# Gated cross attention with an eight-expert feed-forward layer: batch 1's gate scores from two-part products

### Which function is being tuned?

```python
# x: (2, 512, 128), context: (2, 77, 128), 8 experts, hidden size 256, fp32
def attention(q_in, k_v):
    sim = einsum('bid,bjd->bij', q_in @ Wq + bq, k_v @ Wk + bk) * 128 ** -0.5
    return einsum('bij,bjd->bid', softmax(sim), k_v @ Wv + bv)

def experts(x):
    top, index = top_k(einsum('btd,ed->bte', x, gate_w), 2)
    probs = sum(one_hot(index) * softmax(top)[..., None], axis=-2)   # (b, t, 8)
    h1, h2 = split(einsum('btd,ehd->bteh', x, w12))                  # 256 each
    return sum(probs[..., None] * einsum('bteh,edh->bted', silu(h1) * h2, w3), axis=-2)

x = x + tanh(g_xattn) * attention(layernorm(x), context)
x = x + tanh(g_ffn) * experts(layernorm(x))
```

### Which lines change?

For batch 1 alone. The gate scores are products of the normed token columns in two parts with the gate weights in two parts (`gate_pair`, made by GpSimd at its start), so that `x_gate(1)`, `attend_gate(1)` and VectorE's `gate_scores(1)` go. The attended rows are multiplied behind step 3 instead of step 4, the sums of the exponentials come from a VectorE sum. VectorE norms the tokens (step 6) where ScalarE did; the transposes move from step 11 to step 8, the probabilities' chain to steps 10 to 13. VectorE transposes the probabilities, and four DMAs write them to HBM. The high parts of weights 8 and 9 go from GpSimd to ScalarE, and `power` of batch 1's second norm goes ahead of `w_low(10)`.

```diff
-HIGH_BY_POOL = (0, 5, 6, 7, 8, 9)
+HIGH_BY_POOL = (0, 5, 6, 7)
 # SyncE
-            sp.wait_ge(s_pc, 2)
-            sp.dma_start(scratch, prob_row[:]).then_inc(s_scratch, 16)
+            sp.wait_ge(s_pp, 2)
+            for q in range(4):
+                sp.dma_start(scratch.rearrange("e (i q t) -> q (e i) t", i=T, q=4)[q],
+                             prob_t[q * P // 4:(q + 1) * P // 4]).then_inc(s_scratch, 16)
 # GpSimd
+            gate_w = par_b[:, C_GATE:C_GATE + E]
+            pool.wait_ge(s_par_b, 16)
+            pool.tensor_copy(gate_pair[:, 0], gate_w).then_inc(s_gp, 1)
+            pool.wait_ge(s_gp, 1)
+            pool.tensor_tensor(out=gate_pair[:, 1], in0=gate_w, in1=gate_pair[:, 0], op=ALU.subtract).then_inc(s_gp, 1)
             power(0, 0, slice(0, T))
...
             for h in range(3, 11):
                 if h in HIGH_BY_POOL:
                     w_high(h)
+                if h == 10:
+                    power(3, 3, slice(0, T))
                 w_low(h)
             low_part(0)
             w_low(11)
-            power(3, 3, slice(0, T))
 # ScalarE
-                if s in (9, 10):
-                    act.wait_ge(s_nmr, 1)
-                    for i in range(2 * (s - 9), 2 * (s - 9) + 2):
-                        act.activation(x2_n[:, 1, i], x2[:, 1, i], ACT.Identity, bias=shift_n[:, i:i + 1],
-                                       scale=rstd[:, 3, i:i + 1]).then_inc(s_xn, 1)
+                if s == 9:
+                    x2_high(1, 2, slice(0, TOK))
                 if s == 12:
-                    x2_high(1, 2, slice(0, TOK))
-                if s == 14:
                     gap(1)
-                if s == 17:
-                    prob_columns(1)
 # VectorE
+            def normalise(b, which_tiles):
+                dve.wait_ge(s_rstd, 5 if b else 3 + which_tiles.start // 2)
+                for i in range(which_tiles.start, which_tiles.stop):
+                    dve.tensor_scalar(x2_n[:, b, i], x2[:, b, i], moments[:, B + b, i, 0:1], rstd[:, B + b, i:i + 1],
+                                      ALU.subtract, ALU.mult).then_inc(s_xn, 1)
...
+                if s == 2:
+                    inverses_1()                  # reduce_sum of e_row, then reciprocal
                 if s == 3:
-                    inverses_1()
-                    gate_scores(1)
+                    dve.wait_ge(s_o, 5)           # then residual_tile(1, 0..3)
                 if s == 4:                        # was: residual tiles at 4 and 5, part_stats at 5 and 6
+                    all_noted()                   # then part_stats of the four tiles
                 if s == 5:
                     variances(B + 1, all_tiles)   # was at step 6
...
+                if s == 6:
+                    normalise(1, all_tiles)
+                if s == 9:
+                    x2_low(1, 2, slice(0, TOK))   # was at step 12
+                if s == 11:
+                    best_two(1)                   # was at step 13; places 12, probabilities 13
 # TensorE
+            def gate_scores():
+                for i in range(T):
+                    gate = tiles(ps_gate, 2 * E)[:, i]
+                    cols = slice(i * P, (i + 1) * P)
+                    pe.matmul(gate, x2_hi[:, 1, cols], gate_pair[:].rearrange("p r e -> p (r e)"), start=True, stop=False)
+                    last = pe.matmul(gate[:, 0:E], x2_lo[:, 1, cols], gate_pair[:, 0], start=False, stop=True)
+                return last
...
-            x_gate(1, 0)
             x2_transpose(0, 2)
             x2_transpose(0, 3).then_inc(s_x2t, 1)
-            for i in range(1, T):
-                last = x_gate(1, i)
...
                 if s == 3:
-                    for i in range(T):
-                        last = attend_gate(1, i)
-                if s == 4:
-                    pe.wait_ge(s_sc[1], 1)
                     for i in range(T):
                         last = attend(1, i)
...
-                if s == 11:
+                if s == 8:
                     for i in range(T):
                         last = x2_transpose(1, i)
-                if s == 16:
-                    prob_transposes(1)
+                if s == 10:
+                    pe.wait_ge(s_xlo, 3)
+                    pe.wait_ge(s_gp, 2)
+                    gate_scores().then_inc(s_gsc, 1)
```

More of the change, by code:

```diff
@@ L30 @@
 DX = D + E
-C_SUM, C_VAL, C_VG, DS = 0, 1, 1 + D, DX + 2
+C_SUM, C_VAL, C_VG, DS = 0, 1, 1 + D, DX + 1
 PIECES = (2, 2, 4, 4, 4)
@@ L112, in build @@
         wq_centred = sb("wq_centred", [P, D])
+        gate_pair = sb("gate_pair", [P, 2, E], F32R)
         k_col = sb("k_col", [P, B * J])
@@ L117, in build @@
         v_row = sb("v_row", [J, B, DS])
-        xg = sb("xg", [P, B, T, E])
+        xg = sb("xg", [P, T, E])
         stats = sb("stats", [P, 2 * B, T, 6])
@@ L128, in build @@
         e_row = sb("e_row", [P, B, T, J])
+        e_sum = sb("e_sum", [P, T])
         e_inv = sb("e_inv", [P, B, T])
-        shift_n = sb("shift_n", [P, T])
         e_col = sb("e_col", [J, B, TOK])
@@ L139, in build @@
         p12 = sb("p12", [P, B, T, 2])
-        prob_1 = sb("prob_1", [P, T, E])
+        prob_1 = sb("prob_1", [P, E, T])
+        prob_t = sb("prob_t", [P, P // 4])
         prob_pair = sb("prob_pair", [P, T, P], F32R)
         prob_col = sb("prob_col", [P, TOK], F32R)
-        prob_row = sb("prob_row", [E, TOK])
         prob_row_0 = sb("prob_row_0", [E, TOK])
@@ L168, in build @@
         ps_vc, ps_g = H2[1], Y[1][:, 0:E]
-        ps_xg = [H2[0][:, 0:T * E], PB[1][:, 0:T * E]]
+        ps_xg = H2[0][:, 0:T * E]
         ps_x = [PB[0], Y[1]]
@@ L173, in build @@
         ps_o = [[PB[1], H2[1], H1[0], H1[1]], [Y[1]] * T]
-        ps_og = [Y[b][:, 0:T * (E + 1)].rearrange("p (i n) -> p i n", n=E + 1) for b in range(B)]
+        ps_og = Y[0][:, 0:T * E].rearrange("p (i n) -> p i n", n=E)
         ps_x2 = [[PB[1], PB[1], PB[0], PB[0]], [Y[1]] * T]
-        ps_prob = [Y[0], Y[1]]
+        ps_prob, ps_gate = Y[0], Y[1]
         room = [Y[b][:, 160:] for b in range(B)]
@@ L184, in build @@
         prob_0 = room[0][:, 192:224].rearrange("p (i e) -> p i e", e=E)
-        gap_0, gap_1 = [r[:, 224:228] for r in room]
+        gap_0 = room[0][:, 224:228]
         sc_part = room[0][:, 256:288].rearrange("p (i e) -> p i e", e=E)
@@ L200, in build @@
         s_scratch, s_spread = sem("probs_in_scratch"), [sem(f"probs_spread{q}") for q in range(E // 2)]
-        s_const, s_zeros, s_gates, s_gp = sem("pool_consts"), sem("zeros_ready"), sem("gates_ready"), sem("half_gates_ready")
+        s_const, s_zeros, s_gates, s_gp = sem("pool_consts"), sem("zeros_ready"), sem("gates_ready"), sem("gate_weights_ready")
         s_kps, s_k, s_wqs, s_wq = sem("k_psum"), sem("k_ready"), sem("wq_mean_ready"), sem("wq_centred_ready")
@@ L206, in build @@
         s_centre, s_gps, s_g = sem("centre_ready"), sem("gate_psum"), sem("gate_ready")
-        s_xgps, s_xg = sem("x_gate_psum"), [sem("x_gate_ready0"), sem("x_gate_ready1")]
+        s_xgps, s_xg = sem("x_gate_psum"), sem("x_gate_ready")
         s_stats1, s_var1 = sem("x_stats_ready1"), sem("x_variance_steps1")
-        s_og, s_inv, s_sc = sem("gate_attended_psum"), sem("inverse_sums_ready"), [sem("scores_ready0"), sem("scores_ready1")]
+        s_og, s_inv, s_sc0 = sem("gate_attended_psum"), sem("inverse_sums_ready"), sem("scores_ready0")
         s_chain = sem("vector_chain")
@@ L215, in build @@
         s_et, s_ec, s_o = sem("exp_transposed_psum"), sem("exp_columns_ready"), sem("attended_psum")
-        s_xn, s_nmr = sem("x2_normed_ready"), sem("minus_mean_rstd_ready")
+        s_xn, s_gsc = sem("x2_normed_ready"), sem("gate_scores_psum")
         s_x2t, s_xhi, s_xlo = sem("x2_transposed_psum"), sem("x2_hi_ready"), sem("x2_lo_ready")
@@ L247, in _ @@
                              scratch_0[e:e + n].unsqueeze(0).broadcast_to([P, n, TOK])).then_inc(s_spread_0[q], 16)
-            sp.wait_ge(s_pc, 2)
-            sp.dma_start(scratch, prob_row[:]).then_inc(s_scratch, 16)
-            sp.wait_ge(s_scratch, 16)
-            sp.wait_ge(s_pb1, E - PICKED)
+            sp.wait_ge(s_pp, 2)
+            for q in range(4):
+                sp.dma_start(scratch.rearrange("e (i q t) -> q (e i) t", i=T, q=4)[q],
+                             prob_t[q * P // 4:(q + 1) * P // 4]).then_inc(s_scratch, 16)
+            sp.wait_ge(s_scratch, 16 * 4)
             for q in range(E // 2):
+                if 2 * q + 2 > PICKED:
+                    sp.wait_ge(s_pb1, 2 * q + 2 - PICKED)
                 sp.dma_start(spread_b[:, 2 * q:2 * q + 2],
@@ L375, in gap @@
                 act.activation(half_tanh[:, b], diff[:, b], ACT.Tanh, scale=-0.5).then_inc(s_gap, 1)
-                act.wait_ge(s_gp, 2)
+                act.wait_ge(s_gp, 4)
                 act.wait_ge(s_gap, b + 1)
@@ L380, in gap @@
                                    scale=half_gate[:, 1 - r:2 - r]).then_inc(s_p12, 1)
[L382 to L387, removed]
             def bring(g):
@@ L417, in _ @@
```

(105 more changed lines are left out.)

### What does the profiler show before the change?

The page is one execution under the profiler, slowest core; times in us unless marked ns, Lnnn a source line. Parts: engine busy times, 40 slices in busy tenths (PEclk is TensorE's granted clock), DMA queues, the critical chain, the costliest instruction groups (busy, mean ns, idle before and its releaser), DMA issues.

```text
span 93.2 us, 1532 instructions
## 1 busy us (share of the span) xinstructions
PE 88.8 (95%) x446; PEld 72.6 (78%) x446; DVE 64.3 (69%) x184; ACT 63.0 (68%) x132; POOL 67.5 (72%) x79
## 2 busy tenths in 40 slices
PE   5999999999999999999999999999999999999960
PEld 4698898978878778768887888888888888888940
DVE  2368798889579997547998373966758898665041
ACT  2565577699358699999696662767996959862210
POOL 6868555999967899999975564098698498996000
PEclk9999999999999999999999999999999999999997
DMA  2969970000002850000000005980000020000002
GB/s 66 303 212 372 425 319 11 0 0 0 0 0 83 284 207 0 0 0 0 11 0 0 0 11 183 396 322 0 7 0 0 0 113 0 4 0 0 0 30 83
DMA packets 2776, 8.01 MB, mean 86 GB/s; under 512 B 320, under 2 KB 960, under 8 KB 2768
## 3 DMA queue, kind: packets, MB, share of 16 engines
q1 hardware_dynamic: 2480, 7.70, 22.7%
q10 hardware_dynamic: 288, 0.22, 0.8%
HBM read 7.36 MB, written 0.56 MB: 85 GB/s over the span
## 4 chain that ended last, share of the span: by engine, by line
PE 85%; ACT 8%; issue 2%; DVE 2%; ACTq 0%; DVEq 0%
PE H1a L784 11%; PE H1b L784 11%; PE H2b L784 11%; PE H2a L784 11%; PE Yb L819 4%; PE Yb L823 3%; PE Yb L821 3%; PE Ya L741 3%; PE Ya L821 3%; PE Ya L823 3%; PE Ya L819 3%; ACT w_hi L354 2%; ACT hid_hi L440 2%; ACT x_n L463 1%; PE Yb L758 1%
## 5 line engine op out<-in xcount | busy, mean ns | idle before, releaser
L301 POOL TENSOR_TENSOR hid_lo<-hid,hid_hi 128x512 fp32r<-128x512 f32 x31 | 39.6, 1301 | 10.2 <-ACT hid_hi L440 10.2
L440 ACT ACTIVATE hid_hi<-hid 128x512 fp32r<-128x512 f32 x32 | 19.4, 623 | 2.2 <-DVE hid L610 2.2
L295 POOL TENSOR_TENSOR w_lo<-w_raw,w_hi 128x384 fp32r<-128x384 f32 x16 | 16.2, 1014 | 3.5 <-DVE x_n L549 1.8
L600 DVE TENSOR_TENSOR glu<-silu,H2a 128x512 f32<-128x512 f32 x16 | 11.0, 687 | 9.1 <-ACT silu L434 5.7
L434 ACT ACTIVATE silu<-H1b 128x512 f32<-128x512 f32 x15 | 8.9, 595 | 8.0 <-PE H1b L784 7.7
L600 DVE TENSOR_TENSOR glu<-silu,H2b 128x512 f32<-128x512 f32 x15 | 10.3, 687 | 5.6 <-ACT silu L434 3.8
L434 ACT ACTIVATE silu<-H1a 128x512 f32<-128x512 f32 x16 | 9.4, 590 | 2.9 <-PE H1a L784 2.8
L610 DVE TENSOR_TENSOR hid<-glu,PBa 128x512 f32<-128x512 f32 x16 | 10.9, 681 | 0.1
L610 DVE TENSOR_TENSOR hid<-glu,PBb 128x512 f32<-128x512 f32 x16 | 10.6, 682 | 0.1
L784 PE MATMUL H1a<-x_hi,w_hi 128*128 128x512 f32 (+1 forms) x17 | 6.9, 406 | 0.2 <-ACT x_hi L371 0.2
L784 PE MATMUL H2a<-x_hi,w_hi 128*128 128x512 f32 (+1 forms) x17 | 6.5, 382 | 0.0
(11 more groups left out here) (238 smaller groups left out, 214.5 us busy)
## 6 DMA issues: line engine op xcount, KB each, us to landing
spread_b<-scratch SPq DMA_DIRECT2D x5, 512.0 KB, 4.6
w_raw<-weights SPq DMA_DIRECT2D x3, 768.0 KB, 6.1
w_raw<-weights SPq DMA_DIRECT2D x2, 384.0 KB, 3.7
spread_b<-scratch SPq DMA_DIRECT2D x1, 768.0 KB, 5.7
x_in<-x SPq DMA_DIRECT2D x2, 256.0 KB, 3.3
out<-x_n SPq DMA_DIRECT2D x1, 256.0 KB, 2.0
out<-x_n SPq DMA_DIRECT2D x2, 128.0 KB, 1.7
par_a<-params_a ACTq DMA_DIRECT2D x1, 142.0 KB, 3.2
```

Source lines behind the costliest of these rows:

```text
L295: pool.tensor_tensor(out=w_lo[:, h], in0=w_raw[:, h], in1=w_hi[:, h], op=ALU.subtract).then_inc(s_wlo, 1)
L301: pool.tensor_tensor(out=hid_lo[:, s % RING], in0=hid[:, s % SHORT], in1=hid_hi[:, s % RING], op=ALU.subtract).then_inc(s_hlo, 1)
L440: act.activation(hid_hi[:, s % RING], hid[:, s % SHORT], ACT.Copy).then_inc(s_hhi, 1)
L600: dve.tensor_tensor(glu[:, s % RING], silu[:, s % SHORT], H2[bank_of(s)][:], ALU.mult).then_inc(s_glu, 1)
```

### How long did it take before?

| | before |
|---|---|
| time, median of 3 (lowest to highest) | 94.62 us (94.34 to 94.92) |
| profiled execution: its time; its span | 94.97 us; 93.2 us |
| PE (TensorE matmul) busy | 88.8 us, 95% of the span |
| DVE (VectorE) busy | 64.3 us, 69% |
| ACT (ScalarE) busy | 63.0 us, 68% |
| POOL (GpSimd) busy | 67.5 us, 72% |
| granted TensorE clock, mean | 0.994 of full |
| chain that ended last | PE 85%, ACT 8%, issue 2%, DVE 2% |

### Did it help?

Run time went up by 1.9%.

The changed kernel takes 96.32 us (median of 6 runs, 95.86 to 96.83), the kernel before 94.56 us (6 runs, 94.12 to 94.92). The ratio is 1.0191, 95% interval [1.0142, 1.0239]: slower, by about 1.8 us. The profiled execution took 96.83 us, its span is 95.0 us.

A forecast was written before the change was run, and what follows sets the result against it. TensorE was taken to bound the kernel, at work 95% of the span from about 14 to 86 us. About 0.8 us of net work removed, less 0.2 us of waits, gave 94.0 us, within 93.3 to 94.8 us.

The forecast's parts named there:

- The step that failed: Batch 1's norms: ScalarE's 1.7 us of norms and VectorE's added work were claimed to be off the path.
- about 0.8 us of its work go: TensorE's net work: -0.79 for `attend_gate(1)`, -0.44 for `prob_transposes(1)`, -0.15 for `x_gate(1)`, +0.55 for gate scores, about -0.8 us.
- The added gate scores: Eight small one-pass products added on TensorE for batch 1's gate scores, put at 0.55 us; eight took 0.79 us before.
- The waits around steps 8 to 10: TensorE's waits for GpSimd's later first `hid_lo` and for the token columns at step 10, put at 0.2 us together.
- The strongest way to a loss: GpSimd exceeds TensorE's step time through the last `w_low`, `down` waits; some 1.8 us lost, 95.6 us; slower by over 1%: 0.1.

### Why was the prediction wrong?

The prediction was 94.0 us, within 93.3 to 94.8 us, with one chance in ten of a loss over 1%; the kernel took 96.32 us, 1.9% over before. The main cause: VectorE's four norms of batch 1, moved from ScalarE into a stretch where GpSimd works without a pause, took 3.94 us, since each lasted until a GpSimd instruction ended; with GpSimd held idle until they were done, the same four took 1.11 us. With their rows read from PSUM in place of SBUF (which leaves out the residual and the softmax's scale) and the transposes behind all four, they took 406 ns each beside a working GpSimd, and the kernel took 93.73 us, 0.990 of before.

- **The step that failed** said that ScalarE's 1.7 us of norms and VectorE's added work are off the path. VectorE's added work got no term in the sum, and what runs beside it on GpSimd was not asked. The norms pushed VectorE's product `glu(7)` to 34.42 us; TensorE then waited 0.9 us for the normed tokens, 0.4 us for that product, and 0.4 us for the tokens' low part at the gate scores, and ScalarE stood idle for 3.75 us. These waits add up to 1.7 us, yet TensorE's products behind them start 2.44 us later than with the norms from PSUM (1.82 us at the transposes, 0.62 us at the gate scores), so the idle time in the profile is less than what the stall cost.
- The Trainium skill, "SBUF — State Buffer", section "Who interferes with whom", says that VectorE and GpSimd share a pair of SBUF ports, that a VectorE instruction in a two-port mode, which `tensor_scalar` can enter, or with two SBUF inputs beside a GpSimd instruction that reads SBUF, needs it, and that the second to come waits for the whole instruction of the first. The runs agree: norms beside a working GpSimd took 1042 ns on average as one-input `tensor_scalar`, and 1092 ns with two SBUF inputs; with GpSimd held idle they took 346 ns, and with their rows from PSUM 406 ns at GpSimd's full work. The one-input norms ended about 0.1 us behind the end of a GpSimd instruction. That is less than a norm's own 0.34 us, so the rows show that a norm waits, but not that it starts only when GpSimd is done; and no row shows the two-port mode itself. The same section of the Trainium skill says that DMAs do not contend with the engines; here, with GpSimd held idle, the norms took 342 to 347 ns under a DMA share of 0.94.
- **The trace before had signs of it.** In the kernel before GpSimd waits for VectorE's norms of batch 0 before it starts `w_low(1)` and `w_low(2)`, as the listing has it, and those norms met no GpSimd instruction:

```profile
13.49 1.00 POOL L295 TENSOR_TENSOR w_lo<-w_raw,w_hi 128x384 fp32r<-128x384 f32 x1 [0.83 <-DVE x_n L549]
```

  And one small sum, made once for each batch while GpSimd was at work, took 381 ns where both inputs lay in SBUF, 191 ns where one of them lay in PSUM:

```profile
L544 DVE TENSOR_TENSOR sc<-Ya,xg x1: 191/191/191, 18.0 to 18.0; 128x32 f32<-128x32 f32 x1
L544 DVE TENSOR_TENSOR sc<-sc,xg x1: 381/381/381, 24.2 to 24.2; 128x32 f32<-128x32 f32 x1
```

- **That TensorE bounds the kernel, and that about 0.8 us of its work go, held in size.** With the norms from PSUM the stretch from the first product of the expert layer to the last transposes is 0.96 us shorter than before. Part of that is luck. The added gate scores were put too low: from 37.16 to 37.97 us they took 0.81 us there, not 0.55, so these eight small products came no cheaper than the eight of `attend_gate(1)` that went (0.79 us). Against it the moved transposes, which the sum left out, came cheaper: 0.35 us from their start to the next product (32.54 to 32.89) where it had been 0.79 us (39.78 to 40.57).
- **The waits around steps 8 to 10 were sized well but for the norms.** The prediction put 0.2 us on GpSimd's late `hid_lo` and the gate scores together. With the power ahead of `w_low(10)`, the first `hid_lo` started at 30.92 us instead of 29.43, and TensorE waited 0.18 us for it; with the norms from PSUM that was 0.17 us, and the gate scores waited for nothing. The strongest way to a loss that was named, a GpSimd too slow for `down`, for 95.6 us, is not what happened, near as the number is: with the norms from PSUM GpSimd's order is the same and the kernel is faster than before.

### What carries over to other kernels?

Before work goes to VectorE, look at what GpSimd does in the same stretch: a norm of 0.34 us that VectorE reads from SBUF lasted as long as the GpSimd instruction beside it, 1.0 to 1.3 us, and GpSimd's line in the timeline shows it, not VectorE's busy share. Where a kernel makes GpSimd wait for VectorE, ask what that wait protects before the same work is put elsewhere. The ways out are operands in PSUM where they are there anyway, a quiet stretch of GpSimd, or ScalarE, whose four norms took 485 ns each beside a working GpSimd in the kernel before; no run here kept the rest of the change with the norms on ScalarE. Holding GpSimd back cured the norms, but TensorE then waited 2.0 us for its late `hid_lo`, and the kernel took 95.41 us, still more than before.

### What did the runs show of the hardware that was not expected?

- Both forms of the norm stalled alike beside GpSimd: 1042 ns each as `tensor_scalar`, 1092 ns as `scalar_tensor_tensor`; alone they also take the same, 338 to 345 ns and 343 to 352 ns.
- GpSimd was hardly slowed in the meantime: its `hid_lo` took 1.26 to 1.30 us beside the stalled `tensor_scalar` norms, 1.31 to 1.34 us beside the `scalar_tensor_tensor` ones, and 1.30 us on average in the whole changed kernel. VectorE paid for nearly all of the meeting.
- A norm that reads PSUM takes 406 ns, 63 ns more than from SBUF undisturbed, and is the cheaper one by far beside a working GpSimd.
